# A graph network's first edge layer: one-hots from VectorE to ScalarE, lookup masks from ScalarE to VectorE

## The chip, the cores and the metric

The kernel runs on one core of one Trainium2 chip. The metric is device time in microseconds (us) of one execution, the median of several. Four engines share the work: TensorE (PE in the profile; its weight loads are PEld), VectorE (DVE), ScalarE (ACT) and GpSimd (POOL). SyncE (SP) issues most plain DMAs; GpSimd issues the gathers.

## The reference, cut to what matters

3125 nodes of 256 features, 50000 edges sorted by target node. Four layers follow each other: graph attention, a mixture of experts, a second graph attention, a second mixture of experts. The change lies in the first graph attention, of which this is the edge part (8 heads of 32 features):

```python
h_src = h[src]
alpha = jnp.einsum('ehf,hf->eh', h_src, a_src) + jnp.einsum('ehf,hf->eh', h_dst, a_dst)
alpha = jnp.where(alpha >= 0, alpha, 0.2 * alpha)
seg_max = jax.ops.segment_max(alpha, dst, num_segments=N)
exp_a = jnp.exp(alpha - seg_max[dst])
seg_sum = jax.ops.segment_sum(exp_a, dst, num_segments=N)
alpha = exp_a / jnp.maximum(seg_sum[dst], 1e-10)
agg = jax.ops.segment_sum(h_src * alpha[:, :, None], dst, num_segments=N)
```

## The kernel before

The edges are cut into 416 steps of up to 128 edges; all edges of a step have their targets in one window of 128 nodes. 16 steps make a batch, so there are 26 batches, and 4 steps make a group. `edges_first` does the layer; five instruction streams run beside each other and are held together by semaphores.

For every step GpSimd gathers 128 source rows (256 features and 8 scores) into `g`, a ring of three batches: one indirect DMA a step (L827). It waits only where the ring's slot is still read by the sums of three batches before.

Two kinds of 0/1 matrices move data between edges and nodes. The **lookup mask** `to_dst` (nodes x edges, bf16, 128x2048 a batch) is TensorE's weight for fetching the targets' scores (L1069). The **one-hot** `of_dst` (edges x nodes, f32, four buffers, one to a group of 4 steps, 128x512 each) is its weight for the sums per node (L1104). Both are also stored to memory by SP (L803, L807), since the second edge layer loads them again. An index of a padded edge lies far outside, so that its row or column is all zero.

In the kernel before, ScalarE makes the lookup mask in two passes, |p - rel| and then relu(1 - .) (L1018, L1021), for the batch two ahead, and VectorE makes each group's one-hot by one comparison (`hot`, L913).

Per batch m VectorE then: adds up the scores of batch m+1 (`scores`, L846, which waits for that batch's gathered rows), rescales the accumulators (L903, L905), multiplies the gathered rows of groups 0 to 2 by the probabilities (`values`, L926), finds running maxima of batch m+1 (L852 to L874), and adds each step's sum to one of two accumulators (`add`, L936). ScalarE makes the exponentials of batch m+1 (`fall_factor`, L1035; `probabilities`, L1039 and L1041) and multiplies the rows of group 3 (`values`, L1029). In the last two batches GpSimd multiplies groups 1 and 2 (L835). TensorE goes through the sums of batch m in steps and puts the lookups of batch m+2 between sums 6 to 13.

The order on each engine is written out by hand; nothing schedules it. `hot_ready` counts groups: it tells TensorE that a group's one-hot and, where VectorE makes them, its products are there, and SP that the one-hot can be stored. `kept` tells that the stores of a batch have landed.

In the second edge layer VectorE makes another mask of the lookup mask's kind by one comparison, in place: L1383, 128x1024 bf16 against one number per partition.

Of the kernel before, what the change touches and what calls it, by code (L numbers as in the profile page):

```python
# [20 lines left out]
ALU = mybir.AluOpType  # L21
# [3 lines left out]
P = 128  # L25
# [666 lines left out]
def edges_first(nc, k, a, ctx, accs):  # L692
# [69 lines left out]
    msg_by_pool = sem("msg_by_pool")  # L762
    hot_ready = sem("hot_ready")
    summed = sem("summed")
    added = sem("added")
# [4 lines left out]
    PER_BATCH = 16 * (1 + GROUPS)  # L770
    bias_in, all_bias_in = k.loads_in, k.expect_loads(1)

    def wait_kept(eng, m):
# [65 lines left out]
    def _(v):  # L839
# [68 lines left out]

        def hot(m, q):
            at = m * BATCH + q * GROUP  # L910
            wait(v, summed, at - BATCH + GROUP)
            wait_kept(v, m - 1)
            return v.tensor_tensor(of_dst[q][:, :, :], k.iota_row[:, :].unsqueeze(1).to_broadcast([P, GROUP, P]),  # L913
                                   k.rel_col[:, at:at + GROUP].unsqueeze(2).to_broadcast([P, GROUP, P]), ALU.is_equal)

        def hot_alone(m, q):
            hot(m, q).then_inc(hot_ready, 1)

        def values(m, q, half, groups=1):
            if q == half == 0:  # L920
                v.wait_ge(prob_in_rows, m + 1)
            lo = q * GROUP + half * GROUP // 2
            steps = slice(lo, lo + GROUP // 2)
            vals = g[m % R][:, steps, 0:D].rearrange("p s (h f) -> p s h f", h=H)
            pr = ps_p.rearrange("p (s h) -> p s h", h=H)[:, steps, :]
            ins = v.tensor_tensor(vals, vals, pr.unsqueeze(3).to_broadcast([P, GROUP // 2, H, F]), ALU.mult)  # L926
            if half:
                ins.then_inc(hot_ready, groups)

# [19 lines left out]
        for acc in accs:  # L949
            c.link(v.memset(acc[:, :, :], 0.0))  # L950
        scores(0)
        step_maxima(0)
# [3 lines left out]
        for m in range(LAST_BATCH - 1):  # L956
            scores(m + 1)
            hot(m, 0)
            w = load_windows(m)
            rescale(m, w)  # L960
            values(m, 0, 0)
            values(m, 0, 1)
            step_maxima(m + 1)
            hot(m, 1)
            values(m, 1, 0)
            values(m, 1, 1)
            across_steps(m + 1)
            add(m, [0], w)
            hot(m, 2)
            add(m, [1], w)  # L970
            values(m, 2, 0)
            factors(m + 1)
            add(m, [2], w)
            values(m, 2, 1)
            hot_alone(m, 3)
            add(m, [3], w)
            add(m, range(4, 8), w)
            differences(m + 1, w, [8, 9, 10])
            add(m, range(11, BATCH), w)
            if m >= 5 and m % 4 == 1 and m // 4 <= WROUNDS:  # L980
                add_bias(m // 4 - 1)
        m = LAST_BATCH - 1
        w = load_windows(m)
        hot(m, 0)
        rescale(m, w)
        values(m, 0, 0)
        values(m, 0, 1)
        scores(LAST_BATCH)
        hot_alone(m, 1)
        hot_alone(m, 2)  # L990
        step_maxima(LAST_BATCH)
        add(m, range(0, 2), w)
        across_steps(LAST_BATCH)
        add(m, [2], w)
        hot_alone(m, 3)
        add(m, [3], w)
        factors(LAST_BATCH)
        last_w = load_windows(LAST_BATCH)
        add(m, range(4, 8), w)
        differences(LAST_BATCH, w, [8, 9, 10])  # L1000
        hot(LAST_BATCH, 0)
        hot(LAST_BATCH, 1)
        add(m, range(11, BATCH), w)
        values(LAST_BATCH, 0, 0)
        values(LAST_BATCH, 0, 1, groups=2)
        rescale(LAST_BATCH, last_w)
        hot_alone(LAST_BATCH, 2)
        hot_alone(LAST_BATCH, 3)
        add(LAST_BATCH, range(BATCH), last_w)

    @block.scalar
    def _(act):
        def masks(m):
            if m >= BATCHES:
                return
            act.wait_ge(steps_in[m % R], 32 * (m // R + 1))
            wait_kept(act, m - R)
            act.activation(to_dst[m % R][:, :], rel[m % R][:, :], ACT.Abs, scale=-1.0, bias=k.iota_col[:, 0:1]  # L1018
                           ).then_inc(distances, 1)
            act.wait_ge(distances, m + 1)  # L1020
            act.activation(to_dst[m % R][:, :], to_dst[m % R][:, :], ACT.Relu, scale=-1.0, bias=k.ones[:, 0:1]  # L1021
                           ).then_inc(masks_ready, 1)

# [19 lines left out]

        masks(0)
        masks(1)
        fall_factor(0)
        probabilities(0)
        for m in range(LAST_BATCH):
            masks(m + 2)
            act.wait_ge(prob_in_rows, m + 1)  # L1050
            values(m, range(12, 14))
            fall_factor(m + 1)
            values(m, range(14, 16))
            probabilities(m + 1)
        act.wait_ge(prob_in_rows, BATCHES)
        values(LAST_BATCH, range(12, 16))

    @block.tensor
    def _(pe):
# [34 lines left out]
        def sums(m, steps):  # L1094
            for s in steps:
                t, q = m * BATCH + s, s // GROUP
                if s % GROUP == 0:
                    pe.wait_ge(hot_ready, m * GROUPS + q + 1)
                    if (m, q) in BY_POOL:
                        pe.wait_ge(msg_by_pool, BY_POOL[m, q])  # L1100
# [1963 lines left out]
```

## Time and profile before

| | us |
|---|---|
| median of 3 runs | 1843.47 |
| lowest, highest | 1840.63, 1845.88 |
| the profiled execution | 1847.34 |
| its span | 1845.6 |
| TensorE, VectorE busy | 1307.0, 1403.1 |
| ScalarE, GpSimd busy | 935.2, 1085.2 |

The first edge layer lies between about 62 and 636 us of the span. Busy times are shares of stages with different limits; what a change is worth in this one is read from its own rows. A row of a group gives busy time and mean length of one instruction, then the idle time of its engine just before, with what ended it. On the timeline a row begins with start and length.

### The profile page before, as it was taken

What the parts mean: (1) busy time and instruction counts of PE and PEld (TensorE: products, weight loads), DVE (VectorE), ACT (ScalarE), POOL (GpSimd) and SP (SyncE); (2) the same over time, 40 slices, a digit from 0 to 9 for tenths busy, and PEclk for the clock granted to TensorE, in tenths of its full rate; (3) what the DMA queues carried; (4) which work ended last, traced back from release to release, by engine and by line L of the source; (5) the groups of instructions that cost most, each with busy time, mean ns of one, the idle gap of its engine ahead of it and who ended that gap; (6) DMA issues with size and microseconds to landing.
All of it is one profiled execution on the core that took longest, in us unless ns stands there. A gap on an engine that the chain in (4) does not pass through costs nothing. (4 is left out here: it accounts for less than half of the span.)

```text
span 1845.6 us, 29221 instructions
## 1 busy us (share of the span) xinstructions
PE 1307.0 (71%) x7043; PEld 921.3 (50%) x7043; DVE 1403.1 (76%) x3587; ACT 935.2 (51%) x3225; POOL 1085.2 (59%) x1146
## 2 busy tenths in 40 slices
PE   6346656665566468999795787877787878867086
PEld 5234434443344366777453455555555555456075
DVE  6558888888889962544867899999999999675444
ACT  3345555545545352332351476777777777346043
POOL 3677777777777200000416777777777777474556
PEclk9668777777777758999997799999999999876588
DMA  5566666667666209200247888888888888436392
GB/s 151 157 186 209 206 215 204 206 208 208 214 205 198 85 1 321 81 1 1 91 171 254 261 262 259 250 267 264 273 263 271 253 270 255 136 114 154 142 333 65
DMA packets 168854, 353.60 MB, mean 192 GB/s; under 512 B 27831, under 2 KB 64776, under 8 KB 168564
## 3 DMA queue, kind: packets, MB, share of 16 engines
q0 software_dynamic: 58192, 175.85, 31.4%
q1 hardware_dynamic: 106501, 172.46, 28.7%
q10 hardware_dynamic: 4000, 3.41, 0.6%
q8 instruction: 67, 1.10, 0.2%
q14 instruction: 94, 0.77, 0.1%
HBM read 268.43 MB, written 87.33 MB: 193 GB/s over the span
## 5 line engine op out<-in xcount | busy, mean ns | idle before, releaser
L827 POOL DMA_INDIRECT e_rows<-h_rows,src_col x416 | 414.8, 997 | 136.8 <-issue 123.4
L1345 POOL DMA_INDIRECT e_rows<-kv_rows,src_col x320 | 307.0, 959 | 101.2 <-issue 67.3
L1104 PE MATMUL e_sum<-e_rows,e_of_dst 128*128 128x264 f32 x832 | 294.5, 497 | 85.6 <-DVE e_rows L926 78.3
L1564 ACT ACTIVATE e_rows<-e_rows 128x64 f32<-128x64 f32 x1152 | 281.4, 336 | 0.3
L1627 PE MATMUL e_query<-q,e_to_dst 128*128 x1248 | 203.6, 295 | 75.1 <-DVE e_rows L1398 56.9
L1104 PEld LDWEIGHTS e_sum<-e_rows,e_of_dst 128*128 128x128 f32 x832 | 177.7, 240 | 126.1 <-DVE e_rows L926 82.2
L1667 PE MATMUL e_sum<-e_rows,e_of_dst 128*128 128x260 f32 x640 | 187.4, 416 | 1.3 <-POOL e_rows L1274 0.7
L1627 PEld LDWEIGHTS e_query<-q,e_to_dst 128*128 128x128 bf16 x1248 | 120.2, 100 | 131.4 <-issue 92.0
L1029 ACT ACTIVATE e_rows<-e_rows 128x32 f32<-128x32 f32 x832 | 181.0, 305 | 0.1
L1486 DVE TENSOR_TENSOR acc<-acc,e_sum 128x260 f32 x346 | 145.5, 420 | 42.1 <-DVE acc L1486 19.4
L1345 POOL DMA_INDIRECT x<-kv_rows,src_col x96 | 91.7, 955 | 73.4 <-POOLq L2149 39.8
L1667 PEld LDWEIGHTS e_sum<-e_rows,e_of_dst 128*128 128x128 f32 x640 | 111.7, 196 | 24.0 <-DVE acc L1486 8.9
L2219 POOL TENSOR_TENSOR xb<-acc,bo 128x1280 f32<-128x1280 f32 x3 | 7.4, 2470 | 193.3 <-DMA beta<-in_L_gnn_beta 193.3
L1391 DVE TENSOR_TENSOR e_rows<-e_rows,e_relation 128x512 f32<-128x512 f32 x160 | 108.7, 679 | 9.5 <-DMA e_rows<-kv_rows,src_col 9.2
L1398 DVE TENSOR_TENSOR e_rows<-e_rows,e_query 128x512 f32<-128x512 f32 x160 | 108.0, 675 | 0.0
L1404 DVE TENSOR_REDUCE e_scores<-e_rows 128x8 f32<-128x512 f32 x160 | 107.7, 673 | 0.0
L1620 PEld LDWEIGHTS e_relation<-rel,e_to_typ 64*128 64x128 bf16 x1248 | 50.5, 97 | 97.0 <-issue 57.1
L926 DVE TENSOR_TENSOR e_rows<-e_rows,e_probabilities 128x512 f32<-128x512 f32 x148 | 96.1, 677 | 0.9
L936 DVE TENSOR_TENSOR acc<-acc,e_sum 128x264 f32 x208 | 86.6, 416 | 11.5 <-PE e_sum L1104 7.5
L1620 PE MATMUL e_relation<-rel,e_to_typ 64*128 64x64 bf16 x1248 | 74.9, 196 | 28.6 <-DVE e_to_typ L1383 13.1
L2007 PE MATMUL ps_h<-xt,w 128*128 128x320 f32 x320 | 90.6, 442 | 5.7 <-ACT hid L2027 3.1
L1564 ACT ACTIVATE x<-x 128x64 f32<-128x64 f32 x380 | 93.2, 335 | 0.1
(429 smaller groups left out, 2728.5 us busy)
## 6 DMA issues: line engine op xcount, KB each, us to landing
step_of<-e_of_dst SPq DMA_DIRECT2D x104, 256.0 KB, 2.2
e_of_dst<-step_of SPq DMA_DIRECT2D x104, 256.0 KB
sorted_rows<-zeros SPq DMA_DIRECT2D x1, 14560.0 KB
comb<-sorted_rows SPq DMA_DIRECT2D x56, 260.0 KB
e_rel<-step_rel SPq DMA_DIRECT2D x26, 512.0 KB, 4.3
step_to<-e_to_dst SPq DMA_DIRECT2D x26, 512.0 KB, 5.7
e_to_dst<-step_to SPq DMA_DIRECT2D x52, 256.0 KB
e_rows<-h_rows,src_col POOLq DMA_INDIRECT x416, 3.3
```

What stands on the lines that cost most here:

```text
L827: pool.indirect_dma_start(out=g[t // BATCH % R][:, t % BATCH, :], out_offset=None, in_=k.h_rows[:, :], in_offset=bass.IndirectOffsetOnAxis ...
L1029: ins = act.activation(x, x, ACT.Copy, scale=row[:, D + h:D + h + 1])
L1104: pe.matmul(psm[t % NB], of_dst[q][:, s % GROUP, :], g[m % R][:, s, :], start=True, stop=True).then_inc(summed, 1)
L1345: pool.indirect_dma_start(out=rows_at(t, 1)[:, 0, :], out_offset=None, in_=k.kv_rows[:, :], in_offset=bass.IndirectOffsetOnAxis(ap=k.src_c ...
L1391: c.inc(v.tensor_tensor(keys, keys, ps_r[q % 2].unsqueeze(2).to_broadcast([P, QP, H, F]), ALU.add))
L1398: v.tensor_tensor(keys, keys, ps_q[q % 2][:, :, :], ALU.mult).then_inc(look_used, 1)
L1404: v.tensor_reduce(sc2[:, at, :], keys.rearrange("p s (h f) -> p s h f", h=H), AX_X, ALU.add).then_inc(scored, 1)
L1486: v.tensor_tensor(acc[:, w[t % 8], :], acc[:, w[t % 8], :], psm[t % NB], ALU.add).then_inc(added, 1)
L1564: ins = act.activation(x, x, ACT.Copy, scale=row[:, plo + h:plo + h + 1])
L1620: mm = pe.matmul(ps_r[q % 2][:, t, :], to_typ[h // 2 % 2][typ, s * P:(s + 1) * P], k.by_typ[typ, j, :], start=(j == 0), stop=(j == 2))
L1627: mm = pe.matmul(ps_q[q % 2][:, t, :], to_dst[h % 2][:, s * P:(s + 1) * P], k.by_dst[:, w[t], j, :], start=(j == 0), stop=(j == 2))
L1667: pe.matmul(psm[t % NB], of_dst[q % GROUPS][:, s % GROUP, :], rows_at(t, 1)[:, 0, plo:R1], start=True, stop=True).then_inc(summed, 1)
```

## The change

VectorE's four comparisons `hot` of a batch go. ScalarE makes the same one-hots in two passes: for each step of a group |rel - p| over 128 columns (4 Abs), then relu(1 - .) over the group's 512 columns (one Relu). Groups 0 and 1 of batch m+1 come before the probabilities of m+1, groups 2 and 3 behind them. The lookup mask goes to VectorE as one comparison for a batch, behind the products of group 2. A new semaphore, `values_ready`, tells TensorE of VectorE's products, since `hot_ready` is now ScalarE's alone. `hots` waits, as `hot` did, for the sums of the batch before that read the buffer and for its stores. The diff, cut to its core:

```diff
+        for q in range(GROUPS):
+            if q not in BY_ACT and (m, q) not in BY_POOL:
+                values_no[m, q] = len(values_no) + 1
...
-        def hot(m, q):
-            at = m * BATCH + q * GROUP
-            wait(v, summed, at - BATCH + GROUP)
-            wait_kept(v, m - 1)
-            return v.tensor_tensor(of_dst[q][:, :, :], k.iota_row[:, :].unsqueeze(1).to_broadcast([P, GROUP, P]),
-                                   k.rel_col[:, at:at + GROUP].unsqueeze(2).to_broadcast([P, GROUP, P]), ALU.is_equal)
...
+        def masks(m):
+            if m >= BATCHES:
+                return
+            v.wait_ge(steps_in[m % R], 32 * (m // R + 1))
+            wait_kept(v, m - R)
+            v.tensor_scalar(to_dst[m % R][:, :], rel[m % R][:, :], k.iota_col[:, 0:1], None, ALU.is_equal
+                            ).then_inc(masks_ready, 1)
...
             if half:
-                ins.then_inc(hot_ready, groups)
+                ins.then_inc(values_ready, 1)
...
+        masks(0)
+        masks(1)
         scores(0)
...
             scores(m + 1)
-            hot(m, 0)
             w = load_windows(m)
             rescale(m, w)
             values(m, 0, 0)
             values(m, 0, 1)
             step_maxima(m + 1)
-            hot(m, 1)
...
             add(m, [0], w)
-            hot(m, 2)
             add(m, [1], w)
             values(m, 2, 0)
             factors(m + 1)
             add(m, [2], w)
             values(m, 2, 1)
-            hot_alone(m, 3)
+            masks(m + 2)
             add(m, [3], w)
...
     def _(act):
-        def masks(m):
...
-            act.activation(to_dst[m % R][:, :], rel[m % R][:, :], ACT.Abs, scale=-1.0, bias=k.iota_col[:, 0:1]
-                           ).then_inc(distances, 1)
-            act.wait_ge(distances, m + 1)
-            act.activation(to_dst[m % R][:, :], to_dst[m % R][:, :], ACT.Relu, scale=-1.0, bias=k.ones[:, 0:1]
-                           ).then_inc(masks_ready, 1)
+        def hots(m, groups):
+            for q in groups:
+                at = m * BATCH + q * GROUP
+                wait(act, summed, at - BATCH + GROUP)
+                wait_kept(act, m - 1)
+                for s in range(GROUP):
+                    ins = act.activation(of_dst[q][:, s, :], k.iota_row[:, :], ACT.Abs, scale=-1.0,
+                                         bias=k.rel_col[:, at + s:at + s + 1])
+                ins.then_inc(distances, 1)
+                act.wait_ge(distances, m * GROUPS + q + 1)
+                act.activation(of_dst[q][:, :, :], of_dst[q][:, :, :], ACT.Relu, scale=-1.0, bias=k.ones[:, 0:1]
+                               ).then_inc(hot_ready, 1)
...
-        masks(0)
-        masks(1)
+        hots(0, range(GROUPS))
         fall_factor(0)
         probabilities(0)
         for m in range(LAST_BATCH):
-            masks(m + 2)
             act.wait_ge(prob_in_rows, m + 1)
             values(m, range(12, 14))
             fall_factor(m + 1)
             values(m, range(14, 16))
+            hots(m + 1, range(0, 2))
             probabilities(m + 1)
+            hots(m + 1, range(2, GROUPS))
```

Behind the last full round, in the last two batches, the eight comparisons go in the same way. The line numbers of the changed kernel differ: L1013 is the Abs, L1017 the Relu, L920 VectorE's mask, L930 its products, L940 the adds, and L1025, L1031, L1035, L1037 are ScalarE's values, fall factor and probabilities.

How the instructions stand now. ScalarE, one batch in the middle of the layer, before:

```order
L1018 ACTIVATE e0_to_dst2<-e0_rel2,iota_col 128x2048
L1021 ACTIVATE e0_to_dst2<-e0_to_dst2,ones 128x2048
L1029 ACTIVATE e0_rows0<-e0_rows0 128x32 x16
L1035 ACTIVATE e0_factor<-e0_fall 8x1
L1029 ACTIVATE e0_rows0<-e0_rows0 128x32 x16
L1039 ACTIVATE e0_prob<-e0_diff 128x128
L1041 COPY e0_rows1<-e0_probabilities 128x16x8
```

And in the change, from the values of a batch on:

```order
L1025 ACTIVATE e0_rows0<-e0_rows0 128x32 x16
L1031 ACTIVATE e0_factor<-e0_fall 8x1
L1025 ACTIVATE e0_rows0<-e0_rows0 128x32 x16
L1013 ACTIVATE e0_of_dst0<-iota_row,rel_col 128x128 x4
L1017 ACTIVATE e0_of_dst0<-e0_of_dst0,ones 128x512
L1013 ACTIVATE e0_of_dst1<-iota_row,rel_col 128x128 x4
L1017 ACTIVATE e0_of_dst1<-e0_of_dst1,ones 128x512
L1035 ACTIVATE e0_prob<-e0_diff 128x128
L1037 COPY e0_rows1<-e0_probabilities 128x16x8
L1013 ACTIVATE e0_of_dst2<-iota_row,rel_col 128x128 x4
L1017 ACTIVATE e0_of_dst2<-e0_of_dst2,ones 128x512
L1013 ACTIVATE e0_of_dst3<-iota_row,rel_col 128x128 x4
```

The two long passes are gone; two groups of one-hots stand ahead of the probabilities and two behind them, in front of the next values.

VectorE, the middle of a batch, before (`ISA` sets a register for the window; `e_rows<-e_rows,e_probabilities` are the products of group 2):

```order
L926 TENSOR_TENSOR e_rows<-e_rows,e_probabilities 128x2x256
L880 SCALAR_TENSOR_TENSOR e_diag<-ident,e_factor 8x8
L936 ISA
L936 TENSOR_TENSOR acc<-acc,e_sum 128x264
L926 TENSOR_TENSOR e_rows<-e_rows,e_probabilities 128x2x256
L913 TENSOR_TENSOR e_of_dst<-iota_row,rel_col 128x512
L936 ISA
L936 TENSOR_TENSOR acc_odd<-acc_odd,e_sum 128x264
```

And in the change:

```order
L930 TENSOR_TENSOR e_rows<-e_rows,e_probabilities 128x2x256
L886 SCALAR_TENSOR_TENSOR e_diag<-ident,e_factor 8x8
L940 ISA
L940 TENSOR_TENSOR acc<-acc,e_sum 128x264
L930 TENSOR_TENSOR e_rows<-e_rows,e_probabilities 128x2x256
L920 TENSOR_SCALAR e_to_dst<-e_rel,iota_col 128x2048
L940 ISA
L940 TENSOR_TENSOR acc_odd<-acc_odd,e_sum 128x264
```

The comparison of group 3 has given its place to the lookup mask of two batches on; the other three comparisons of a batch left no instruction behind.

## Rows read from the trace of the kernel before

**Rows 1.** The page: costliest groups (busy, mean ns; idle before), DMA issues (us to landing).

```profile
L827 POOL DMA_INDIRECT e_rows<-h_rows,src_col x416 | 414.8, 997 | 136.8 <-issue 123.4
...
step_of<-e_of_dst SPq DMA_DIRECT2D x104, 256.0 KB, 2.2
```

**Rows 2.** Groups by line and form, 100 to 600 us: count, busy us, mean ns, idle.

```profile
L827 POOL DMA_INDIRECT e_rows<-h_rows,src_col x383 | 383.4, 1001 | 116.7 <-issue 113.6 <-PE e_sum L1104 3.0
...
L1029 ACT ACTIVATE e_rows<-e_rows 128x32 f32<-128x32 f32 x756 | 164.6, 305 | 0.0
...
L913 DVE TENSOR_TENSOR e_of_dst<-iota_row,rel_col 128x512 f32<-128x512 f32 x96 | 65.1, 678 | 0.0
...
L1018 ACT ACTIVATE e_to_dst<-e_rel,iota_col 128x2048 bf16<-128x2048 bf16 x23 | 46.1, 2004 | 0.0
L1021 ACT ACTIVATE e_to_dst<-e_to_dst,ones 128x2048 bf16<-128x2048 bf16 x23 | 46.0, 2001 | 0.8
...
L846 DVE TENSOR_REDUCE e_scores<-e_look 128x128 f32<-128x384 f32 x24 | 13.3, 554 | 49.5 <-DMA e_rows<-h_rows,src_col 49.5
```

**Rows 3.** Timeline, three gathers: start us, length us, engine, line, idle before.

```profile
63.85 0.95 POOL L827 DMA_INDIRECT e_rows<-h_rows,src_col  x1 [0.30 <-issue]
...
101.37 0.94 POOL L827 DMA_INDIRECT e_rows<-h_rows,src_col  x1 [0.30 <-issue]
...
602.72 0.95 POOL L827 DMA_INDIRECT e_rows<-h_rows,src_col  x1 [0.30 <-issue]
```

**Rows 4.** Timeline, gathers beside the comparison L913.

```profile
110.11 1.31 POOL L827 DMA_INDIRECT e_rows<-h_rows,src_col  x1 [0.30 <-issue]
...
303.61 0.94 POOL L827 DMA_INDIRECT e_rows<-h_rows,src_col  x1 [0.30 <-issue]
303.83 0.67 DVE L913 TENSOR_TENSOR e_of_dst<-iota_row,rel_col 128x512 f32<-128x512 f32 x1
...
316.25 0.68 DVE L913 TENSOR_TENSOR e_of_dst<-iota_row,rel_col 128x512 f32<-128x512 f32 x1
316.33 1.42 POOL L827 DMA_INDIRECT e_rows<-h_rows,src_col  x1 [0.31 <-issue]
...
590.96 1.41 POOL L827 DMA_INDIRECT e_rows<-h_rows,src_col  x1 [0.30 <-issue]
```

**Rows 5.** Line L1383 (ns min/median/max), and its timeline beside the second layer's gathers.

```profile
L1383 DVE TENSOR_SCALAR e_to_typ<-e_to_typ,e_typ_no x26: 465/480/994, 985.0 to 1547.9; 128x1024 bf16<-128x1024 bf16 x26
...
984.54 0.95 POOL L1345 DMA_INDIRECT x<-kv_rows,src_col  x1 [0.30 <-issue]
985.03 0.71 DVE L1383 TENSOR_SCALAR e_to_typ<-e_to_typ,e_typ_no 128x1024 bf16<-128x1024 bf16 x1
...
1107.80 0.96 POOL L1345 DMA_INDIRECT e_rows<-kv_rows,src_col  x1 [0.16 <-issue]
1107.82 0.48 DVE L1383 TENSOR_SCALAR e_to_typ<-e_to_typ,e_typ_no 128x1024 bf16<-128x1024 bf16 x1
...
1318.04 0.47 DVE L1383 TENSOR_SCALAR e_to_typ<-e_to_typ,e_typ_no 128x1024 bf16<-128x1024 bf16 x1
1318.05 1.29 POOL L1345 DMA_INDIRECT e_rows<-kv_rows,src_col  x1
```

**Rows 6.** Timeline of ScalarE: one batch of the first layer, then one of the second.

```profile
311.65 0.31 ACT L1039 ACTIVATE e_prob<-e_diff 128x128 f32<-128x128 f32 x1 [4.65 <-DVE e_diff L896]
...
312.38 0.27 ACT L1041 COPY e_rows<-e_probabilities 128x128 f32<-128x128 f32 x1 [0.42 <-PE e_probabilities L1092]
...
323.49 0.20 ACT L1035 ACTIVATE e_factor<-e_fall 8x1 f32<-8x1 f32 x1 [3.53 <-DVE e_fall L874]
...
1099.87 2.96 ACT L1564 ACTIVATE e_rows<-e_rows 128x64 f32<-128x64 f32 x12
```

**Rows 7.** Timeline of VectorE behind the last gather.

```profile
604.93 3.35 DVE L913 TENSOR_TENSOR e_of_dst<-iota_row,rel_col 128x512 f32<-128x512 f32 x1 [0.81 <-issue]
...
636.00 0.42 DVE L936 TENSOR_TENSOR acc_odd<-acc_odd,e_sum 128x264 f32 x1
```

More of the change, by code:

```diff
@@ L763, in edges_first @@
     hot_ready = sem("hot_ready")
+    values_ready = sem("values_ready")
     summed = sem("summed")
@@ L771, in edges_first @@
     bias_in, all_bias_in = k.loads_in, k.expect_loads(1)
+    values_no = {}
+    for m in range(BATCHES):
+        for q in range(GROUPS):
+            if q not in BY_ACT and (m, q) not in BY_POOL:
+                values_no[m, q] = len(values_no) + 1
     def wait_kept(eng, m):
@@ L907, in rescale, with values @@
             c.wait()
-        def hot(m, q):
-            at = m * BATCH + q * GROUP
-            wait(v, summed, at - BATCH + GROUP)
-            wait_kept(v, m - 1)
-            return v.tensor_tensor(of_dst[q][:, :, :], k.iota_row[:, :].unsqueeze(1).to_broadcast([P, GROUP, P]),
-                                   k.rel_col[:, at:at + GROUP].unsqueeze(2).to_broadcast([P, GROUP, P]), ALU.is_equal)
-        def hot_alone(m, q):
-            hot(m, q).then_inc(hot_ready, 1)
-        def values(m, q, half, groups=1):
+        def masks(m):
[5 more added lines that the diff above has]
+                            ).then_inc(masks_ready, 1)
+        def values(m, q, half):
             if q == half == 0:
@@ L983, in _ @@
         w = load_windows(m)
-        hot(m, 0)
         rescale(m, w)
@@ L988, in _ @@
         scores(LAST_BATCH)
-        hot_alone(m, 1)
-        hot_alone(m, 2)
         step_maxima(LAST_BATCH)
@@ L993, in _ @@
         across_steps(LAST_BATCH)
-        add(m, [2], w)
-        hot_alone(m, 3)
-        add(m, [3], w)
+        add(m, range(2, 4), w)
         factors(LAST_BATCH)
@@ L1000, in _ @@
         differences(LAST_BATCH, w, [8, 9, 10])
-        hot(LAST_BATCH, 0)
-        hot(LAST_BATCH, 1)
         add(m, range(11, BATCH), w)
         values(LAST_BATCH, 0, 0)
-        values(LAST_BATCH, 0, 1, groups=2)
+        values(LAST_BATCH, 0, 1)
         rescale(LAST_BATCH, last_w)
-        hot_alone(LAST_BATCH, 2)
-        hot_alone(LAST_BATCH, 3)
         add(LAST_BATCH, range(BATCH), last_w)
@@ L1012, in _ @@
     def _(act):
-        def masks(m):
[L1014 to L1017, printed above, removed]
-            act.activation(to_dst[m % R][:, :], rel[m % R][:, :], ACT.Abs, scale=-1.0, bias=k.iota_col[:, 0:1]
-                           ).then_inc(distances, 1)
-            act.wait_ge(distances, m + 1)
-            act.activation(to_dst[m % R][:, :], to_dst[m % R][:, :], ACT.Relu, scale=-1.0, bias=k.ones[:, 0:1]
-                           ).then_inc(masks_ready, 1)
+        def hots(m, groups):
[10 more added lines that the diff above has]
+                               ).then_inc(hot_ready, 1)
         def values(m, steps):
@@ L1098, in sums @@
                     pe.wait_ge(hot_ready, m * GROUPS + q + 1)
+                    if (m, q) in values_no:
+                        pe.wait_ge(values_ready, values_no[m, q])
                     if (m, q) in BY_POOL:
```

## The prediction

> **What bounds the kernel now.** I read the page's costliest groups first, then the groups by line of the stretch from 100 to 600 us, then single gathers on the timeline. The page's largest row on any engine is GpSimd's gather of source rows [rows 1]: 416 gathers of 997 ns, and nearly all its idle time (123.4 of 136.8 us) is put down to "issue", not to another engine. In the stretch by line the gather waited 3.0 us for sums of TensorE in all, while VectorE, at the head of its batch, waited 49.5 us for gathered rows [rows 2]. So GpSimd issues gather after gather without pause, and the others follow it. The layer is as long as 416 gathers plus the work behind the last one.
>
> An undisturbed gather takes 0.95 us and the next follows after 1.2507 us: 30 intervals from 63.85 to 101.37 us [rows 3]. From 63.85 to the last one at 602.72 [rows 3] there are 414 intervals; at 1.2507 they would be 517.8 us, and they are 538.9. So 21.1 us go into gathers that are longer than they need be. What lengthens them shows on the timeline [rows 4]. A gather that starts while VectorE is inside the one-hot comparison L913 takes up to 1.42 us instead of 0.95, and ends about 0.83 us after that comparison does (316.25 + 0.68 against 316.33 + 1.42). Where L913 starts 0.22 us after the gather (303.83 against 303.61), the gather takes its 0.94. So the gather needs something at its very start that a running L913 holds, and it loses what is left of L913 less some 0.13 us, at most 0.55. I counted 40 such gathers, the first at 110.11 and the last at 590.96 [rows 4], with 96 comparisons among the gathers: 15.6 us in all. The other 5.5 us stand beside rescaling, the bias and the maxima (L905, L941, L895) and one gather without a cause. L926, whose second input lies in PSUM, lengthens none.
>
> **The change, part by part.**
>
> *Comparisons leave VectorE.* Four L913 of 678 ns go per batch [rows 2], 2.7 us of VectorE. With them go the 15.6 us of lengthened gathers: minus 15.6, on the path. VectorE's own time gives nothing more, since it waits for gathers already.
>
> *A mask comes to VectorE.* One comparison of 128x2048 bf16 per batch, 26 in all. The trace has its half: L1383, 128x1024 bf16, at least 465 ns [rows 5]. At one element a cycle it could not be that short (128x512 f32 takes 678, [rows 2]), so it goes several at a time; twice the elements cost between 0.47 and 0.93 us, and I take 0.73, which is a quarter of the slope of one at a time added to the 465. VectorE is then 2.0 us a batch lighter. That is covered by its waits; were the cover gone, 26 x 0.73 = 19 us would be the price.
>
> What matters is what the mask does to the gathers. L1383 at 1318.04 with a gather at 1318.05 makes it 1.29 us instead of 0.95 [rows 5]: the mask holds back a gather's start as L913 does, though it has one tensor input only. And at 985.03, begun 0.49 us into a gather, L1383 itself takes 0.71 instead of 0.47 [rows 5]: there the gather holds the mask until some 0.73 us into it. L913 shows no such wait. So mask and gather exclude each other at two places of a gather, at its start and from about 0.48 us on. A mask that runs over the second place should hold the gather back there too, but no row shows that, as L1383 is too short: at 1107.82, 0.02 us behind its gather, it ends 0.50 us into it [rows 5], and the gather takes 0.96.
>
> The size of it: let the mask begin at any point of the 1.25 us with like chance. Begun up to 0.6 us before a gather it costs 0 to 0.6 us, on average over the cycle 0.6 x 0.6 / 2 / 1.25 = 0.14. (The same sum for L913, 0.55 x 0.55 / 2 / 1.25 x 96 = 11.6 us, stands against 15.6 counted, so such a sum is good to a third.) Begun 0 to 0.48 us behind the gather's start, it would end 0.25 to 0.73 us too late for the second place: on average over the cycle (0.48 x 0.48 / 2 + 0.25 x 0.48) / 1.25 = 0.19. Together 0.33 x 26 = 8.6 us, which I take; the bounds are 0, if no mask stands in a gather's way, and 0.73 x 26 = 19.
>
> The Trainium skill, "SBUF — State Buffer", section "Who interferes with whom", states the same as a lock: a VectorE instruction with two SBUF inputs shuts out GpSimd's reads only, while one in a mode that uses both ports shuts GpSimd out of reading and writing for the whole instruction, so that it cannot write descriptors. That rule speaks against putting this mask on VectorE; by its first half alone the mask would cost 0.14 x 26 = 3.7 us, by the whole 8.6.
>
> *ScalarE takes the one-hots.* Per batch it loses L1018 and L1021, 2.0 us each [rows 2], and gets four times (four Abs of 128x128, one Relu of 128x512). 756 of L1029, 32 columns each, keep it busy for 164.6 us [rows 2], and twelve of L1564, 64 columns, for 2.96 [rows 6]: 0.218 and 0.247 us each, one behind the other. Carried on, 128 columns take 0.305, four of them 1.22. On a line between a single L1029 (305 ns) and L1021 (2001 ns) a Relu of 512 is 0.71. With 0.04 us for the wait between the passes a group takes 1.97 us and a batch 7.9: plus 3.9 us a batch, 101 us in all. I put them at 0 on the path. ScalarE's round is 7.9 of one-hots + 7.0 of values + 0.2 + 1.0 for probabilities = 16.1 us, against 16 gathers = 20.0. Its order matters more than its sum: after the probabilities (done at 312.65) it makes two groups (to +3.9) and half the values (to +7.4), waits for the fall factor, which came at +10.8 (323.49, [rows 6]) and comes at most 2 us sooner, then makes values (+14.5), two groups (+18.4) and, 1.0 later, the next probabilities: +19.4 at the latest. The next batch's rows come after 20.0.
>
> *Waits that are new.* The one-hots of the next batch wait for the sums that read the same buffer and for the stores of this batch's. The last of those is made at +3.9 and a store lands in 2.2 us by the median [rows 1]; the wait is at +14.5. Behind it stand the probabilities on ScalarE, and behind these VectorE's products. TensorE's lookups of two batches on now wait for the mask in the middle of the batch, at the place of the fourth L913, about where these lookups begin: 0. On SP's queue the stores keep their order. Two masks before the first score fall into the 20 us that the first sixteen gathers take: 0.
>
> *Behind the last gather.* From 602.72 to the last add at 636.00 [rows 7] there are 33.7 us with that add's own 0.42. VectorE loses a comparison that GpSimd's products stretched to 3.35 us (604.93, [rows 7]) and seven others; ScalarE puts two groups, 3.9 us, before its last 32 value products of 7 us, and these end the layer. The bounds are -3 (rescaling is stretched in turn, so not all 3.35 comes back) and +3.9 (all of ScalarE's added work shows); I take -1.
>
> **Sum:** -15.6 + 8.6 - 1.0 = -8.0 us. The profiled execution took 1847.3 us, of which the span is 1845.6, and would take 1839.3. It lies 3.9 us above the median of the three runs, 1843.5 (1840.6 to 1845.9); from the median the same step gives **1835.5**. What a measurement can tell from no change is about 0.3%, 5.5 us.
>
> **Rivals.**
>
> *The mask strikes each time at the worst point.* VectorE starts a batch when the last gather's rows land, so its phase against the gathers may be the same in every batch. If the mask always begins 0.2 to 0.48 us behind a gather's start, or just before it, it costs 0.46 to 0.73 us a batch, 12 to 19 us: 1839 to 1846, no difference that can be told. For it: L913's hits cluster at 1.41 and 1.42 us. Against: only a third of the cycle does it. Chance 0.2.
>
> *The mask strikes hardly ever.* The same locking, a better phase, up to 2 us: 1827 to 1829. It also stands for the case that the second place costs nothing. Chance 0.15.
>
> *ScalarE becomes the bound, and it is slower.* The place is the second half of its round, behind the fall factor. Today a batch lasts 20.8 us (538.9 / 414 x 16). If a group took 2.8 us instead of 1.97, or the stores of the last group landed over 12 us after it was made, the next probabilities would come after more than 20.8, and all engines would follow ScalarE. At 21.4 it is +0.6 x 25 = 15 us: 1858. For it: the chain above leaves only 0.6 us to the gathers' 20.0. Against: most of that chain is a wait that shrinks by the comparisons which VectorE loses before the fall. Chance 0.07.
>
> *The mask is not the fast form.* At one element a cycle it would last over 2 us, longer than a gather's interval, and hold back one or two gathers in each batch by about 1.2 us: 31 instead of 8.6, 1858. L1383 has the same types, so 0.02.
>
> **How the numbers follow.** The forecast's case, gathers in step and a mask that costs 2 to 12 us, has 0.56 and gives 1829 to 1839. Faster by over 0.3% means under 1838: nearly all of this case (0.54) and the whole of the lucky one (0.15): 0.69. Slower takes the two slow cases less a little: 0.08. The rest, 0.23, is the same. The range, 1825 to 1845, takes in the bounds of the mask, and leaves the slow cases out.
>
> **What would show it.** Right: the gathers' mean falls from 997 ns to about 980; the gathers that are still long stand beside the new mask and the rescaling; from the second to the last gather it takes some 532 us; VectorE waits more at the head of a batch; ScalarE is about 100 us busier; no gather waits for a sum. The term of the second place is right if a mask that begins 0.1 to 0.4 us behind a gather's start lengthens it. Wrong: gathers that wait for sums, ScalarE without idle time between fall factor and probabilities, a mask over 1 us, or a layer whose end lies more than 36 us behind its last gather.

## The result and the profile after

The changed kernel takes 1852.2 us (median of 6 runs, 1847.2 to 1855.3) against 1843.9 for the kernel before beside it (6 runs, 1840.6 to 1845.9): ratio 1.0046, 95% interval 1.0032 to 1.0059. It is slower by some 8 us, beyond the 0.3% that can be told; the forecast was 8 us faster. The profiled execution of the changed kernel, 1847.2 us with a span of 1845.4, is the lowest of its runs, and 1847.3, that of the kernel before, is above the median of its own. So the two spans are alike by chance: what comes behind the layer's last add, where nothing was changed, took 1200.3 us in one and 1209.2 in the other, and 1204 to 1209 in the nine profiled experiments. What the layer itself took is read below.

The page of the changed kernel (busy times; gathers with mean and idle before; median us to landing of the one-hots' stores):

```profile
PE 1296.0 (70%) x7043; PEld 915.2 (50%) x7043; DVE 1360.7 (74%) x3509; ACT 1029.7 (56%) x3693; POOL 1076.6 (58%) x1146
...
L833 POOL DMA_INDIRECT e_rows<-h_rows,src_col x416 | 407.6, 980 | 147.9 <-issue 114.7
...
step_of<-e_of_dst SPq DMA_DIRECT2D x104, 256.0 KB, 5.9
```

The gathers did what was forecast: a mean of 980 ns against 997 [rows 1], 7.2 us less in all. ScalarE is 94.5 us busier (1029.7 against 935.2), VectorE 42.4 us less busy. Yet the stores of one-hots land after 5.9 us, not 2.2 [rows 1].

Groups by line and form of the changed kernel, 100 to 600 us (busy us, mean ns, idle before and its end):

```profile
L833 POOL DMA_INDIRECT e_rows<-h_rows,src_col x381 | 374.2, 982 | 127.2 <-issue 104.3 <-PE e_sum L1102 22.9
...
L1013 ACT ACTIVATE e_of_dst<-iota_row,rel_col 128x128 f32<-128x128 f32 x368 | 116.4, 387 | 0.0
...
L940 DVE TENSOR_TENSOR acc<-acc,e_sum 128x264 f32 x184 | 77.0, 419 | 22.7 <-PE e_sum L1102 19.2 <-DVE acc_odd L940 0.2
...
L1017 ACT ACTIVATE e_of_dst<-e_of_dst,ones 128x512 f32<-128x512 f32 x92 | 66.4, 722 | 3.0
...
L1065 PE MATMUL e_look<-ad,e_to_dst 128*128 x368 | 40.0, 176 | 15.4 <-DVE e_to_dst L920 14.9
...
L920 DVE TENSOR_SCALAR e_to_dst<-e_rel,iota_col 128x2048 bf16<-128x2048 bf16 x23 | 16.9, 734 | 0.0
...
L852 DVE TENSOR_REDUCE e_scores<-e_look 128x128 f32<-128x384 f32 x24 | 13.2, 550 | 18.0 <-DMA e_rows<-h_rows,src_col 18.0
...
L1031 ACT ACTIVATE e_factor<-e_fall 8x1 f32<-8x1 f32 x23 | 4.7, 202 | 121.7 <-DVE e_fall L880 121.7
...
L909 DVE SCALAR_TENSOR_TENSOR acc<-e_fac,acc 128x8 f32 x24 | 4.1, 170 | 76.6 <-issue 76.6
```
And the kernel before, at the line that has become L909:

```profile
L903 DVE SCALAR_TENSOR_TENSOR acc<-e_fac,acc 128x8 f32 x24 | 4.0, 167 | 16.8 <-issue 16.8
```
Three things have turned round. The gather L833 now waits 22.9 us for sums of TensorE instead of 3.0 [rows 2]. VectorE at the head of its batch (L852) waits 18.0 us for rows instead of 49.5 [rows 2], and all of that in the first batches. And at L909, the first instruction of the rescaling, VectorE stands still for 76.6 us put down to "issue", instead of 16.8. ScalarE, with its two new passes (L1013, L1017), still has 121.7 us of idle time at the fall factor (L1031), so it is not the bound. The round of VectorE, from one batch's scores to the next's with the waits for sums in it, is: VectorE falls behind until the ring of three batches is full, and then GpSimd, whose slots are free only after the sums, follows its pace. The first gather that waits for a sum starts at 287.31 us.

What stands in front of L909 is a load of the 16 window numbers of a batch into VectorE's registers (`load_windows`, L786 before, L792 now; such rows have no busy time of the engine). Line L786 of the kernel before, then L792 of the changed kernel (ns min/median/max, first and last start):

```profile
L786 DVEq TENSOR_LOAD <-win_row x26: 1095/1101/2128, 105.2 to 616.8; - x26
```
```profile
L792 PEldq TENSOR_LOAD <-win_row x26: 1102/1105/1289, 60.8 to 603.0; - x26
L792 DVEq TENSOR_LOAD <-win_row x26: 1101/3494/4372, 104.4 to 623.9; - x26
```
The same load, the same words: 1.10 us before, 3.49 us in the middle now, up to 4.37. TensorE's own load of the same kind, at another place of the batch, takes 1.11. The timeline of the changed kernel around one such load (SPq: the queue's issues):

```profile
424.26 3.77 SPq L813 DMA_DIRECT2D step_of<-e_of_dst  x4
...
424.78 0.55 DVE L852 TENSOR_REDUCE e_scores<-e_look 128x128 f32<-128x384 f32 x1
...
425.69 0.29 DVE L854 SCALAR_TENSOR_TENSOR e_scores<-e_scores 128x128 f32<-128x128 f32 x1
429.78 0.23 DVE L909 SCALAR_TENSOR_TENSOR acc<-e_fac,acc 128x8 f32 x1 [3.79 <-issue]
...
446.10 0.55 DVE L852 TENSOR_REDUCE e_scores<-e_look 128x128 f32<-128x384 f32 x1
```
And of the kernel before:

```profile
299.63 7.83 SPq L807 DMA_DIRECT2D step_of<-e_of_dst  x4
...
316.04 0.29 DVE L848 SCALAR_TENSOR_TENSOR e_scores<-e_scores 128x128 f32<-128x128 f32 x1
317.41 0.17 DVE L903 SCALAR_TENSOR_TENSOR acc<-e_fac,acc 128x8 f32 x1 [0.48 <-issue]
...
319.72 0.32 SPq L807 DMA_DIRECT2D step_of<-e_of_dst  x1
```
In the kernel before SP sends the four stores of a batch one by one over 7.8 us, and none of them beside the load: the first waits for `hot_ready`, which came with the products of group 0, behind the load. It starts at 319.72, while the load began at 316.14 and took 1.10. VectorE waits 0.48 us at L903, since the comparison of group 0 ran while the load did. In the change the one-hots of a batch are ready, or nearly, when SP comes to them, and the four stores of 256 KB go within 3.8 us, just while VectorE loads its registers (from 425.71 to 429.61): 3.79 us of standing still, and no comparison left to run beside it. From scores to scores it takes 446.10 - 424.78 = 21.3 us without one wait for rows.

The first gather, the last one and the last add of the layer in the changed kernel:

```profile
61.38 1.05 POOL L833 DMA_INDIRECT e_rows<-h_rows,src_col  x1 [10.34 <-POOLq L224]
...
605.66 0.95 POOL L833 DMA_INDIRECT e_rows<-h_rows,src_col  x1 [0.30 <-issue]
...
644.72 0.43 DVE L940 TENSOR_TENSOR acc_odd<-acc_odd,e_sum 128x264 f32 x1
```
From the first gather to the last it takes 544.3 us; in the kernel before, from its first at 62.49 us to the one at 602.72 [rows 3], 540.2. From there to the end it takes 39.5 instead of 33.7 [rows 3, 7]. The layer is 9.8 us longer from its first gather on, which answers to the medians' 8.4.

The gathers and the new mask in the changed kernel:

```profile
159.30 1.17 POOL L833 DMA_INDIRECT e_rows<-h_rows,src_col  x1 [0.30 <-issue]
159.61 0.73 DVE L920 TENSOR_SCALAR e_to_dst<-e_rel,iota_col 128x2048 bf16<-128x2048 bf16 x1
...
222.72 1.53 POOL L833 DMA_INDIRECT e_rows<-h_rows,src_col  x1 [0.30 <-issue]
223.39 0.73 DVE L920 TENSOR_SCALAR e_to_dst<-e_rel,iota_col 128x2048 bf16<-128x2048 bf16 x1
...
438.01 0.73 DVE L920 TENSOR_SCALAR e_to_dst<-e_rel,iota_col 128x2048 bf16<-128x2048 bf16 x1
438.07 1.51 POOL L833 DMA_INDIRECT e_rows<-h_rows,src_col  x1 [0.30 <-issue]
```
The mask takes 0.73 us. Begun 0.31 us into a gather it ends at 160.34, and the gather at 160.47; begun 0.67 us into one it ends at 224.12, and the gather at 224.25; begun 0.06 us ahead of one it ends at 438.74, and the gather 0.84 later. So both places are real: the gather is held at its start as by L913, and again, by masks begun 0.28 to 0.68 us into it, until 0.13 us after the mask's end. The prediction's third reading, that a gather can hold the mask as it held L1383 at 985.03 [rows 5], did not come back: all 26 masks last 0.73 to 0.75 us, whatever their place.

### The profile page after: what moved, and what is told of

Read it like the earlier page. It is cut to its first block and busy times, and to the rows that moved or that the text cites. A ratio compares the mean times of both kernels' runs of the same rounds, so it can differ in the third digit from the quotient of the medians.

```text
span 1845.4 us, 29615 instructions
## 1 busy us (share of the span) xinstructions
PE 1296.0 (70%) x7043; PEld 915.2 (50%) x7043; DVE 1360.7 (74%) x3509; ACT 1029.7 (56%) x3693; POOL 1076.6 (58%) x1146
## 5 line engine op out<-in xcount | busy, mean ns | idle before, releaser
L833 POOL DMA_INDIRECT e_rows<-h_rows,src_col x416 | 407.6, 980 | 147.9 <-issue 114.7
L1102 PE MATMUL e_sum<-e_rows,e_of_dst 128*128 128x264 f32 x832 | 290.4, 492 | 125.8 <-issue 120.6
L1025 ACT ACTIVATE e_rows<-e_rows 128x32 f32<-128x32 f32 x832 | 181.0, 305 | 0.0
L1013 ACT ACTIVATE e_of_dst<-iota_row,rel_col 128x128 f32<-128x128 f32 x416 | 131.6, 387 | 2.7 <-PEq L224 2.7
L940 DVE TENSOR_TENSOR acc<-acc,e_sum 128x264 f32 x208 | 87.2, 419 | 27.6 <-PE e_sum L1102 23.2
L930 DVE TENSOR_TENSOR e_rows<-e_rows,e_probabilities 128x512 f32<-128x512 f32 x148 | 96.2, 678 | 0.9
```

The lines of the kernel that those rows point to most:

```text
L833: pool.indirect_dma_start(out=g[t // BATCH % R][:, t % BATCH, :], out_offset=None, in_=k.h_rows[:, :], in_offset=bass.IndirectOffsetOnAxis ...
L1013: ins = act.activation(of_dst[q][:, s, :], k.iota_row[:, :], ACT.Abs, scale=-1.0, bias=k.rel_col[:, at + s:at + s + 1])
L1025: ins = act.activation(x, x, ACT.Copy, scale=row[:, D + h:D + h + 1])
L1102: pe.matmul(psm[t % NB], of_dst[q][:, s % GROUP, :], g[m % R][:, s, :], start=True, stop=True).then_inc(summed, 1)
```

## Experiments

Theory A: the register load beside the four stores takes VectorE past the gathers' pace. A1: the stores lengthen it; A2, a rival: ScalarE's new stream does. Rival B: ScalarE's added work sets the pace. Rival C: the late mask makes TensorE's lookups, and so its sums, late. A further rival: the mask costs the gathers more than forecast. "Mean" is that of the 416 gathers in the profiled execution.

| run | us | ratio to the kernel before | mean ns |
|---|---|---|---|
| the change | 1852.2 | 1.0046 (1.0032 to 1.0059) | 980 |
| e1_load_early | 1839.6 | 0.9974 (0.9960 to 0.9989) | 981 |
| e2_stores_later | 1841.4 | 0.9986 (0.9975 to 0.9997) | 988 |
| e3_row_in_psum | 1829.1 | 0.9925 (0.9908 to 0.9942) | 959 |
| e4_load_mask_early | 1836.0 | 0.9955 (0.9938 to 0.9971) | 982 |
| e5_mask_slow | 1832.7 | 0.9930 (0.9909 to 0.9952) | 957 |
| e6_mask_alone | 1883.5 | 1.0208 (1.0184 to 1.0231) | 1038 |
| e7_mask_early | 1838.3 | 0.9975 (0.9962 to 0.9988) | 981 |
| e8_mask_alone_early | 1848.8 | 1.0018 (1.0007 to 1.0029) | 1011 |
| e9_mask_slow_fast_end | 1832.6 | 0.9924 (0.9908 to 0.9941) | 965 |

**e1: the load moved forward.** The changed kernel, with the registers of the next batch loaded behind the mask:

```diff
+        w = load_windows(0)
...
             scores(m + 1)
-            w = load_windows(m)
             rescale(m, w)
...
             masks(m + 2)
+            next_w = load_windows(m + 1)
             add(m, [3], w)
...
+            w = next_w
```

> The changed kernel, but VectorE loads a batch's 16 window registers half a batch earlier, right behind the lookup mask, instead of between the scores and the rescaling. Theory A (the slow register load, 3.5 us by the median against 1.1 before, lengthens VectorE's round to 21.2 us and so sets the pace): the idle time ahead of the rescaling falls from 3.2 us a batch to under 0.5, the load takes about 1.1 at its new place, VectorE's round would be under 19 us, so the gathers set the pace again at 20.0 us and what the mask adds, about 20.6: 1852 - 0.6 x 25 = 1837 us or a little less. Rival B (ScalarE's added work sets the pace): 1852, no change. Rival C (the lookups that TensorE starts late, behind the mask, set the pace): 1845 to 1852.

Its load line, then two groups from 100 to 600 us:

```profile
L792 DVEq TENSOR_LOAD <-win_row x26: 1096/1098/1347, 91.9 to 606.1; - x26
```
```profile
L852 DVE TENSOR_REDUCE e_scores<-e_look 128x128 f32<-128x384 f32 x25 | 13.9, 556 | 76.9 <-DMA e_rows<-h_rows,src_col 76.9
...
L909 DVE SCALAR_TENSOR_TENSOR acc<-e_fac,acc 128x8 f32 x25 | 4.0, 160 | 0.4 <-issue 0.2 <-DVE acc_odd L940 0.2
```
The load is 1.10 us again, the stop at L909 is gone, and VectorE waits 76.9 us for gathered rows. The gathers set the pace, so B falls. The time, 1839.6, is 2.6 us above what was expected; it is 0.26% under the kernel before (interval 0.11% to 0.40%).

**e2: the stores moved.** The changed kernel, whose four stores wait for the first sum of the batch:

```diff
+            sp.wait_ge(summed, m * BATCH + 1)
             for q in range(GROUPS):
                 sp.wait_ge(hot_ready, m * GROUPS + q + 1)
```

> The changed kernel, but SP holds the four stores of a batch's one-hots until the first sum of that batch is done, some 7 us later, so that they do not run beside the register load. Theory A1 (the load is slow because these stores, sent all at once, are in its way): VectorE's register load falls from 3.5 us to between 1.1 and 2, and the time by 5 to 15 us, to 1837 to 1847, unless the later stores keep ScalarE waiting. Rival A2 (the load is slow because ScalarE makes one-hots at that moment): the load stays at 3.5 us or so and the time at 1852.

The loads of TensorE and VectorE:

```profile
L792 PEldq TENSOR_LOAD <-win_row x26: 1119/2384/3032, 60.9 to 587.7; - x26
L792 DVEq TENSOR_LOAD <-win_row x26: 1097/1105/2211, 104.5 to 611.6; - x26
```
Nothing was changed on VectorE or ScalarE, and VectorE's load is back at 1.1 in the middle. In its place TensorE's load, which now lies beside the stores, has grown from 1.11 to 2.38 us. The long load follows the stores: A1 holds, A2 falls. It is where they lie that counts, not how close together: here the four go within 1.8 to 2.1 us, closer than in the change.

The stores of one-hots are not the only ones. Ten of these 26 loads still take 1.77 to 2.21 us, and so do six of the kernel before. By the starts in the traces each of the 16 begins within 2.2 us of SP's store of a lookup mask (512 KB, sent behind the reads of the next indices); of the other 36, which begin 3.5 us or more behind one, all but two, early in the layer, take 1.10 to 1.11. One such place in the kernel before, where the load begins at 356.68 and takes 2.13 us:

```profile
354.52 0.59 SPq L803 DMA_DIRECT2D step_to<-e_to_dst  x1
...
358.98 0.17 DVE L903 SCALAR_TENSOR_TENSOR acc<-e_fac,acc 128x8 f32 x1 [1.51 <-issue]
```
So in the change a part of the 3.49 us may belong to that store; no run separates the two.

**e3: the gathers' term alone.** The kernel before, whose comparison `hot` reads its row of numbers from PSUM, so that one input only lies in SBUF; nothing is moved between engines. As the row shares a bank of PSUM with the probabilities, the first comparison of a batch also waits until these are copied:

```diff
-            return v.tensor_tensor(of_dst[q][:, :, :], k.iota_row[:, :].unsqueeze(1)...
+            if q == 0 and m < LAST_BATCH - 1:
+                v.wait_ge(prob_in_rows, m + 1)
+            iota = ps_iota if m < LAST_BATCH - 1 else k.iota_row[:, :]
+            return v.tensor_tensor(of_dst[q][:, :, :], iota.unsqueeze(1)...
```

> The kernel before, with one edit: the row of node numbers that the one-hot comparison reads lies in PSUM, in free columns of the bank of the probabilities, so that the comparison has one input in SBUF only; in the last two batches it reads SBUF as before. Theory of the gathers (comparisons with two SBUF inputs hold back gathers that start meanwhile, and the gathers set the pace of the kernel before): the 15.6 us of lengthened gathers beside the comparison go, the gather's mean falls from 997 to about 960 ns, and the time from 1844 to about 1828 us. Rival (VectorE sets the pace before as well, or the lengthening is not due to the second input): 1842 to 1846, no change, or the gathers stay at 997 ns.

The page's row of gathers:

```profile
L829 POOL DMA_INDIRECT e_rows<-h_rows,src_col x416 | 399.0, 959 | 138.1 <-issue 116.8
```
15.8 us of gather time are gone (414.8 to 399.0), as the forecast had counted from single gathers (15.6), and the kernel is 0.75% faster, the lowest median measured here and ahead of both given kernels.

**e4: load and mask forward.** As e1, with the mask ahead of the first add of a batch:

```diff
             across_steps(m + 1)
+            masks(m + 2)
             add(m, [0], w)
...
-            masks(m + 2)
```

> As e1_load_early, and the lookup mask goes ahead of the first add of a batch instead of behind the products of group 2, so that TensorE's lookups do not wait for it. Theory A: with the register load away VectorE has slack, and the earlier mask gives nothing more than another phase against the gathers: within 5 us of e1_load_early. Rival C (late lookups set the pace): 5 to 15 us under e1_load_early.

Two groups, 100 to 600 us:

```profile
L833 POOL DMA_INDIRECT e_rows<-h_rows,src_col x387 | 380.8, 984 | 118.0 <-issue 110.4 <-PE e_sum L1103 7.6
...
L852 DVE TENSOR_REDUCE e_scores<-e_look 128x128 f32<-128x384 f32 x24 | 13.4, 558 | 90.2 <-DMA e_rows<-h_rows,src_col 90.2
```
Every batch now waits for gathered rows, 90.2 us in all. The time is that of the forecast, 1835.5: here VectorE has the cover that the forecast counted on. It is 3.6 us under e1, within the 5 us of theory A: with the load out of the way the late lookups cost little.

**e7: the mask alone forward.** The changed kernel with that same move of the mask; the load stays beside the stores.

> The changed kernel with only the mask moved forward, to the place behind the maxima across steps and ahead of the first add; the window load stays where the change has it, beside the four stores. Theory (the load makes the round, the late lookups some 0.6 us of it): loads still 3.5 us in the middle, VectorE's round 20.5 to 20.8 instead of 21.2, 1842 to 1848. Rival (the lookups have no part in it): 1850 to 1853, round still 21.2. Second rival (the lookups are the whole cause, and the long load is hidden behind them): 1836, no gather waiting for sums.

Four groups, 100 to 600 us:

```profile
L833 POOL DMA_INDIRECT e_rows<-h_rows,src_col x387 | 380.2, 982 | 117.9 <-issue 108.2 <-PE e_sum L1102 9.8
...
L940 DVE TENSOR_TENSOR acc<-acc,e_sum 128x264 f32 x192 | 79.9, 416 | 11.0 <-PE e_sum L1102 7.3 <-DVE acc_odd L940 0.2
...
L1065 PE MATMUL e_look<-ad,e_to_dst 128*128 x384 | 38.9, 175 | 0.0
...
L909 DVE SCALAR_TENSOR_TENSOR acc<-e_fac,acc 128x8 f32 x24 | 4.0, 167 | 77.0 <-issue 77.0
```
A miss, for the better: 1838.3 where 1842 to 1848 were expected. The stop at L909 is as long as in the change (77.0 us), and still the gathers hardly wait (9.8 us). What has gone are the 15 us that the lookups waited for the mask (15.4 to 0.0), and with them 12 us of VectorE's waiting for sums at L940 (22.7 to 11.0) in 24 batches. The four combinations, from the timelines' starts of twenty rounds of VectorE in the middle of the layer, less their waits for rows (waits for sums stay in):

| VectorE's own round, us | mask late | mask early |
|---|---|---|
| load beside the stores | 21.40 (the change) | 20.73 (e7) |
| load early | 17.85 (e1) | 17.30 (e4) |

The load costs 3.4 to 3.6 us a round, the late lookups 0.55 to 0.67. The gathers need 20.5 (e1 and e4 with their waits). Only the sum of both comes clearly past that, so taking away either one gives back nearly all: above the gathers' pace 0.9 us a round costs some 18 us over the layer (583.8 us in the change, 565.5 in e4), below it next to nothing.

**e5: a slow mask with one SBUF input.** As e4, with the node number of the mask read from PSUM:

```diff
-            v.tensor_scalar(to_dst[m % R][:, :], rel[m % R][:, :], k.iota_col[:, 0:1], None, ALU.is_equal
+            v.tensor_tensor(to_dst[m % R][:, :], rel[m % R][:, :], ps_no.to_broadcast([P, BATCH * P]), ALU.is_equal
```

> The changed kernel with its window load and its mask moved forward (as in e4_load_mask_early, 1836.0), and the mask in a slow form: a comparison of 128x2048 bf16 with the node number read from PSUM, so that only one input lies in SBUF. By the slope of the 128x512 comparison (678 ns) it lasts about 2.2 us instead of 0.73. Theory (what costs the gathers is which operands the mask reads and in which mode, not how long it lasts): no gather is lengthened by it, the gathers' mean falls from 982 to about 960 ns, some 9 to 10 us leave the stretch of the gathers, VectorE's round grows by 1.5 to about 18 us and stays below the gathers' 20.0: 1825 to 1829. Rival (any long comparison holds back the gathers that start under it): 24 batches of at least one gather lengthened by up to 1.2 us, 1846 to 1858. Second rival (VectorE's longer round becomes the bound): gathers wait for sums, 1836 or more.

The line of the mask (ns min/median/max), and the page's row of gathers:

```profile
L922 DVE TENSOR_TENSOR e_to_dst<-e_rel,e_probabilities x26: 2267/2269/2289, 77.1 to 583.2; 128x2048 bf16<-128x2048 bf16 x26
```
```profile
L835 POOL DMA_INDIRECT e_rows<-h_rows,src_col x416 | 398.2, 957 | 137.7 <-issue 116.4
```
A mask three times as long lengthens no gather: 42 gathers start while one runs, and the mean is 957 ns. Against e4 (408.7 us in all) 10.5 us of gather time are gone; that is what the fast mask costs them, 8.6 by the forecast. The time is 3.7 us above the expectation. VectorE's round was to grow by 1.5 us and grew by 3.2, from 17.3 to 20.5, since its waits at the adds (L942, L940 in e4) also rose, from 13.0 to 48.0 us in 24 batches, as TensorE's sums went from 491 to 552 ns each; why they did is open. So VectorE fell a little behind the gathers (20.2 a round here), and the layer ended 41.7 us behind its last gather instead of 31.4.

**e9: the same with a fast end.** As e5, the last five masks in the fast form.

> As e5_mask_slow (1832.7), with the mask in the fast form for the last five batches that have one. In e5 VectorE's round was as long as the gathers' and it reached the last gather 41.7 us from the end, against 31.4 in e4. Theory: with the fast form VectorE catches up some 2.5 us a batch, at 0.4 us of gathers each: the tail falls to about 33 us, 1825 to 1828. Rival (the tail is set by the last batches' own work, not by the backlog): 1832 to 1835.

The layer ends 34.1 us behind its last gather, as expected, and the gathers take 3.1 us more, but the median is that of e5. The gain, 5 us by the layer's end in the profiled executions (624.1 against 628.9), does not show in the medians: 1832.6 where 1825 to 1828 were expected. A miss in the time, and open.

**e6: the mask alone.** The kernel before with only the mask moved to VectorE, behind the comparison of group 3:

```diff
             hot_alone(m, 3)
+            masks(m + 2)
             add(m, [3], w)
...
-            masks(m + 2)
             act.wait_ge(prob_in_rows, m + 1)
```

> The kernel before with only the lookup mask moved to VectorE (at the same place as in the change); VectorE keeps its four one-hot comparisons, ScalarE loses its two long passes and gets nothing. Theory: the comparisons' 15.6 us of longer gathers stay and the mask adds its own 9, so the gathers' mean rises from 997 to about 1015 to 1020 ns; VectorE's round is 18.7 + 0.7 = 19.4 us, still below the gathers' 20.8, and the four stores stay spread out, so that the window load stays at 1.1 us in most batches: 1850 to 1855, with few gathers waiting for sums. Rival (a mask that lasts 0.73 us costs the gathers nothing, and the change lost its time to ScalarE's part alone): 1844. Second rival (the later lookups make TensorE's sums late by themselves): over 1856, gathers waiting for sums in most batches.

Groups from 100 to 600 us, then one row of the timeline and two windows within one batch (busy us of PE, PEld, DVE, ACT, POOL; granted clock, DMA share, GB/s):

```profile
L827 POOL DMA_INDIRECT e_rows<-h_rows,src_col x361 | 376.3, 1042 | 125.4 <-issue 100.3 <-PE e_sum L1101 25.1
...
L1101 PE MATMUL e_sum<-e_rows,e_of_dst 128*128 128x264 f32 x692 | 299.5, 578 | 73.7 <-DVE e_rows L934 72.7 <-DVE acc_odd L944 0.9
...
L944 DVE TENSOR_TENSOR acc<-acc,e_sum 128x264 f32 x173 | 72.5, 419 | 37.0 <-PE e_sum L1101 34.0
...
L1066 PE MATMUL e_look<-ad,e_to_dst 128*128 x342 | 41.9, 192 | 43.8 <-DVE e_to_dst L914 43.6
```
```profile
415.55 0.31 PE L1066 MATMUL e_look<-ad,e_to_dst 128*128 x2 [1.81 <-DVE e_to_dst L914]
...
414.00:416.00 2.00, 0.45 (x3) 0.41 (x4) 2.00 (x5) 0.62 (x3) 1.70 (x2) 1.00 0.55 149
417.00:423.00 6.00, 6.00 (x25) 4.02 (x25) 3.38 (x12) 0.31 (x1) 4.48 (x6) 0.50 0.47 124
```
Far slower than the theory's 1850 to 1855: the second rival's outcome. TensorE's lookups wait 43.6 us for the mask. In the batch shown TensorE stood still for 1.8 us until 415.55, with its granted clock at 1.00 (2.4 GHz); from 417 to 423 us, the rest of the sums, the clock was at 0.50 (1.2 GHz), and VectorE waited for them (37.0 us at L944). VectorE, which still makes the comparisons here, has no slack for it. The gathers' mean, 1038 ns, is above the expected 1020 too; what meets what there was not followed further.

**e8: the mask alone, forward.** As e6, with the mask ahead of the first add.

> As e6_mask_alone (1883.5: the kernel before with only the mask moved to VectorE), with the mask moved forward, behind the maxima across steps and ahead of the first add. Theory (in e6 TensorE stood still for 1.8 us in each batch until the late mask came, fell to half its granted clock afterwards, and its sums came late to VectorE): that wait goes, the sums' mean falls from 578 ns to about 500, VectorE's round from 22.2 to about 20 us, and the gathers, still longer by the comparisons and the mask (mean 1015 to 1040), set the pace again: 1850 to 1858. Rival (the longer gathers themselves, 431.8 us in e6 against 414.8, made most of the loss): 1866 or more.

Groups from 100 to 600 us, and the window of the same part of a batch, sums and lookups:

```profile
L827 POOL DMA_INDIRECT e_rows<-h_rows,src_col x379 | 385.3, 1017 | 115.4 <-issue 110.3 <-PE e_sum L1101 5.2
...
L1101 PE MATMUL e_sum<-e_rows,e_of_dst 128*128 128x264 f32 x752 | 276.1, 503 | 91.5 <-DVE e_rows L934 74.3 <-DVE acc_odd L944 8.2 <-DVE acc L944 8.2
```
```profile
409.00:418.00 9.00, 7.18 (x42) 4.78 (x41) 8.50 (x27) 3.23 (x15) 6.66 (x8) 1.00 0.60 163
```
Moving one instruction gives 35 us back, a little more than expected. The lookups do not wait, the clock in this stretch stays at 1.00, the sums' mean falls from 578 to 503 ns. So a late mask alone can cost far more than it does in the change, where TensorE's granted clock from 100 to 600 us is as before (0.76, and 0.75 in the kernel before). What remains against the kernel before is the gathers' time: 420.6 us against 414.8, and the profiled layer is 6.1 us longer (580.1 against 573.9).

## Why the prediction was wrong

**The step that failed** is the one about VectorE's time: "That is covered by its waits", with "On SP's queue the stores keep their order", to which no cost was given, and TensorE's lookups at "0". The order was kept, the moment was not. The cover was there: 17.3 us a round against 20.5 (e4). But moving the one-hots put the four stores beside the register load, which had been 1.10 us and partly hidden behind the first comparison, and became 3.5 us in the open; the forecast never priced the load. The mask at the place of the fourth comparison made lookups and sums 0.6 us later. Together 4.1 us, 0.9 more than the cover. Each is shown by undoing it alone: the load by e1 and e2, the late lookups by e7.

**Held:** The gathers lengthened by the comparison: 15.6 forecast, 15.8 measured (e3). The mask: 0.73 us forecast and measured, its cost to the gathers 8.6 forecast and 10.5 measured (e4 against e5), at both places. The Trainium skill, "SBUF — State Buffer", section "Who interferes with whom", has the lock for the whole instruction in a mode that uses both ports, and none for an instruction outside such a mode with at most one SBUF input: the gather that ends 0.13 us after the mask and the 957 ns of e5 agree with both. ScalarE: 101 us forecast, 94.5 measured, and off the path. The tail: -1.0 forecast, -2.3 in e4 (31.4 against 33.7), though +5.8 in the change, where VectorE comes to it late. The whole sum, 1835.5, is e4's 1836.0, with two terms a little off in opposite directions: the mask's by 1.9 us, the tail's by 1.3.

**The rivals.** The one on the slower side (chance 0.07) had the right sign and the wrong engine: a round past the gathers' pace, but VectorE's, not ScalarE's. The text's own signs of being wrong came true: gathers waiting for sums, and an end more than 36 us behind the last gather.

The hint stood in the trace of the kernel before: the load took up to 2.13 us there, twice its median, in the six batches in which it began within 2.2 us of a large store.

## What to carry to other kernels

When work that ends in a DMA moves to another engine, redo the timeline of the DMAs' starts, not their order alone: work done earlier sends them earlier, and they may land on something that stood clear of them, as this register load did. State slack as one number per round (here 20.5 - 17.3 = 3.2 us) and charge every new wait to it; two that cost next to nothing alone may not be free together. Before moving a VectorE operation away from a gathering GpSimd, try to read one of its inputs from PSUM: that alone gave more (0.75%) than the move in its best form with the fast mask (0.45%, e4).

## What the hardware showed that was not expected

A load of 16 registers, 1.10 us by itself, took 3.5 us in the middle and up to 4.4 beside four stores of 256 KB, on TensorE 2.4 when the stores were moved beside its load (e2), and 1.8 to 2.2 close behind one store of 512 KB. What of the stores holds it (their reads of SBUF, their issue) was not tried. A comparison of 128x2048 bf16 in 0.73 us holds gathers, in most cases for 0.2 to 0.6 us; the same in 2.27 us with one input in PSUM holds none (e5).
